# Merging token stages and attention runs of the two halves of the tokens in a four-block transformer kernel

## What was changed

Between attentions 0 and 5, each engine's program is built from two sequences of steps, one of the attentions and one of the token stages. Every step has a planned time from a small table of estimated durations (`Plan`), and `together` always emits the step whose planned time is lower. Token stages 1 to 5 now go through all phases of one half before the other half; while attention s works on the second half, token stage s+1 can work on the first, and so on. In hardware each engine still executes its one program in order.

To share PSUM, token work in the merged stretch has two accumulator banks (2 and 3) for products, transposes and values alike, and the exponentials of attentions 1 to 4 take one bank at a time (512 columns) instead of two. The hidden layer, the normed rows and the turned probabilities of top-k have one buffer or bank where they had two. GELU and SiLU no longer read PSUM: the product goes with its bias to the hidden buffer, and one instruction works on four tiles there; tanh-GELU of the last stage stays as it was. In SwiGLU all gate tiles come before the other factor's tiles. VectorE's part of the split moves with the token steps, and weight loads and gating are spread by the plan.

```diff
+TILE_US = 1.75
+PHASE_US = {"proj": 3.6, "residual": 2.5, "norm": 2.5, "spread": 2.5, "down": 14.0, "q": 4.5, "qkv": 11.5}
+UP_US = {"gelu": 19.0, "gelu_tanh": 15.0, "swiglu": 31.0}
+UNIT_US = {"cross": 7.0, "window": 5.5, "topk": 19.0}
+BEGIN_US, END_US, LOAD_US = 6.0, 4.0, 3.0
...
+class Plan:
+
+
+
+
+    def __init__(self):
+        self.token, self.attention = {}, {}
+        token_free = attention_free = 0.0
+        done = {(0, 0): 0.0, (0, 1): 6.0}
+        for s in MIDDLE:
+            length = sum(phase_us(ph) for ph in phases_of(TOKEN_STAGES[s]))
+            for c in range(2):
+                self.token[s, c] = max(token_free, done[s - 1, c])
+                token_free = self.token[s, c] + length
+                if s in UNITS_AT:
+                    kind = ATTENTION[s][0]
+                    units = UNITS * UNIT_US[kind]
+                    if kind == "topk" and c == 1:
+                        start = self.attention[s, 0] + units
+                        assert token_free + LOAD_US < start + BEGIN_US - UNIT_US[kind]
+                    else:
+                        start = max(attention_free, token_free + LOAD_US)
+                    self.attention[s, c] = start
+                    done[s, c] = start + BEGIN_US + units + (UNIT_US[kind] if kind == "topk" and c == 0 else END_US)
+                    attention_free = done[s, c]
+
+    def begin(self, s, c, share):
+        return self.attention[s, c] + BEGIN_US * share if (s, c) in self.attention else 0.0
+
+    def unit(self, s, c, i, share):
+        if (s, c) not in self.attention:
+            return 0.0
+        return self.attention[s, c] + BEGIN_US + UNIT_US[ATTENTION[s][0]] * (i + share)
...
+def together(*lanes):
+
+    due = []
+    for lane in lanes:
+        at = next(lane, None)
+        if at is not None:
+            due.append([at, lane])
+    while due:
+        first = min(range(len(due)), key=lambda n: (due[n][0], n))
+        at = next(due[first][1], None)
+        if at is None:
+            due.pop(first)
+        else:
+            due[first][0] = at
+
...
+            banks = (2, 3) if s in MIDDLE else (2, 3, 0, 1)
+
+            def take(count):
+                for _ in range(count):
+                    bank = banks[len(self.uses) % len(banks)]
+                    self.uses.append((bank, used[bank]))
+                    used[bank] += 1
+                n["lin"] += count
+                return n["lin"] - count
+
+            def number_spread(it):
...
+        h = hidden[:, 0:FT * CW].rearrange("p (m t) -> p m t", m=FT)
+        k_all = bf(hidden).rearrange("p (c u n) -> p c u n", c=2, u=UNITS)
+        k_spare = hidden[:, FT * CW:2 * FT * CW].rearrange("p (u n) -> p u n", u=UNITS)[:, :, HG * SP // 2:]
...
-        xn_words = take(2 * 4 * D)
-        xn = [w.rearrange("p (t d) -> p t d", t=4) for w in carve(xn_words, 4 * D, 4 * D)]
+        xn_words = take(4 * D)
+        xn = xn_words.rearrange("p (t d) -> p t d", t=4)
         NPR = 4
         SPLITS = 4
-        probs = carve(take(2 * 2 * CW), 2 * CW, 2 * CW) + carve(xn_words, 2 * CW, 2 * CW)
-
-        probs_cross = probs + [k_all[:, u, N:N + 4 * CW].bitcast(F32) for u in range(2)]
-
-        x32_words = take(2 * CW)
-        x32 = carve(x32_words, CW, CW)
-        o_raw = x32[0]
+        probs_words = take(3 * 2 * CW)
+        probs = carve(probs_words, 2 * CW, 2 * CW, 2 * CW) + [xn_words]
+
+        probs_cross = carve(probs_words, *[CW] * 6)
...
+                if kind == "up":
+                    _, _, bname, how = it["spec"]
+                    for m in range(FT):
+                        yield tile_at(it, m)
+                        n = it["lin"] + m
+                        act.wait_ge(lin_full, n + 1)
+                        func = ACT.Gelu_apprx_tanh if how == "gelu_tanh" else ACT.Identity
+                        nc.scalar.activation(h[:, m, 0:W], ps[:, bank(n), 0:W], func, bias=bias_col(bname, m)).then_inc(bank_free(n), 1)
+                        if m % 4 == 3 and how != "gelu_tanh":
+                            yield tile_at(it, m) + 0.1
+                            wait_emptied(act, n - 1)
+                            wait_emptied(act, n)
+                            batch = h[:, m - 3:m + 1, 0:W]
+                            nc.scalar.activation(batch, batch, ACT.Gelu if how == "gelu" else ACT.Silu)\
+                                .then_inc(hidden_ready if how == "gelu" else gate_ready, 1)
+                if kind in ("q", "qkv"):
...
+                dst = ps[:, PS_EXP + n % 2, :]
+                if kind == "window":
+                    at = first_query(a, p) + e * P
+                    for j in range(HG):
+                        last = nc.tensor.matmul(dst[:, j * P:(j + 1) * P], k_cols(a, u, R_ALL, j, at, P),
+                                                qs[0:R_ALL, j, e * P:(e + 1) * P], start=True, stop=True)
+                elif e < E - 1:
+                    for i in range(per_step):
...
+            yield PLAN.end(s, 1, 0.6)
+            dve_normalise(dve, s, halves(a) - 1)
+
+
+
+        def tokens(part, eng, *more):
+            for s in MIDDLE:
+                yield from part(eng, s, *more)
+
+        def attentions(first_end, short, topk, eng):
+
+            if first_end:
+                yield from first_end(eng, 0)
+            for s in UNITS_AT:
+                if ATTENTION[s][0] == "topk" and topk:
+                    yield from topk(eng, s)
+                else:
+                    for c in range(2):
+                        yield from short(eng, s, c)
 
...
-                    tail = pe_attention(pe, s)
+            pe_self(pe, 0, context_piece)
+            together(attentions(pe_self_end, pe_short, pe_topk, pe), tokens(pe_token, pe))
+            pe_self(pe, 5)
+            alone(pe_self_end(pe, 5))
+            alone(pe_token(pe, 6))
+            alone(pe_short(pe, 6, 0))
+            alone(pe_token(pe, 7))
 
```

More of the change, by code:

```diff
@@ L184, in __init__ @@
         self.stages = []
-        self.xt_last_product = []
-        self.h_last_product = []
+        self.xt_done = []
+        self.uses = []
+        used = [0] * 8
         for s, st in enumerate(TOKEN_STAGES):
             chunks = CHUNKS[s]
[L189 to L192, removed]
-            else:
[L194 to L202, removed]
-            items = []
[L204 to L266, removed]
@@ new lines, in __init__ @@
+            phases = phases_of(st)
+            if s == 0:
+                turns = [(c, t - c) for t in range(len(phases) + len(chunks) - 1) for c in range(len(chunks))]
+            else:
+                turns = [(c, t) for c in range(len(chunks)) for t in range(len(phases))]
+            items = []
+            for c, t in turns:
+                if not 0 <= t < len(phases):
+                    continue
+                ph = phases[t]
+                at = PLAN.token.get((s, c), 0.0) + sum(phase_us(x) for x in phases[:t])
+                items.append(dict(kind=ph[0], spec=ph, c=c, t0=chunks[c][0], nt=chunks[c][1], w=chunks[c][1] * P, at=at, us=phase_us(ph),
+                                  norm=phases[t + 1][1] if ph[0] in ("proj", "down") else None))
@@ L508, in bias_col_head_last, with bank, bank_free, wait_emptied @@
             return bias_cols_hl[:, c:c + 1]
[L510 to L516, removed]
+        def bank(n):
+            return order.uses[n][0]
+        def bank_free(n):
+            return lin_free[bank(n)]
+        def wait_emptied(eng, n):
+            eng.wait_ge(bank_free(n), order.uses[n][1] + 1)
+        def lin_wait(pe, n):
+            if order.uses[n][1]:
+                pe.wait_ge(bank_free(n), order.uses[n][1])
+        def uses_until(s, c):
+            return max(it.get("values", it["lin"] + len(it["tiles"]) - 1) + (it["nt"] // 2 if "values" in it else 1)
+                       for it in order.stages[s] if it["kind"] in ("q", "qkv") and it["c"] <= c)
+        def token_banks_free(eng, s, c):
+            for b in range(4):
+                count = sum(bank_ == b for bank_, _ in order.uses[:uses_until(s, c)])
+                if count:
+                    eng.wait_ge(lin_free[b], count)
+            if s == 0:
+                eng.wait_ge(kc_hi_ready, KC_TILES)
+                eng.wait_ge(vc_ready, 2 * len(KV))
+        def lin_end(s, kind=None):
+            ends = [it["lin"] + {"proj": 2, "down": 2, "spread": KT}.get(it["kind"], 0) for it in order.stages[s]
+                    if "lin" in it and it["kind"] in ((kind,) if kind else ("proj", "down", "spread"))]
+            if not kind:
+                ends += [uses_until(s, len(CHUNKS[s]) - 1)] if TOKEN_STAGES[s]["out"] else []
+            return max(ends)
+        def out_item(s, c):
+            return next(it for it in order.stages[s] if it["kind"] in ("q", "qkv") and it["c"] == c)
+        def splits_until(s, c):
+            it = out_item(s, c)
+            return it["split"] + len(it["tiles"])
         def wait_stored(sp, uses):
@@ L614, in half_tiles @@
```

(117 more changed lines are left out.)

1774 lines of the change are left out of this document (944 added, 830 removed).

## The computation

```python
# block 0
x = x + self_attention(x)
x = x + cross_attention(x, context)              # 154 context rows, masked
x = x + gelu(x @ fc1) @ fc2                      # 256 -> 1024 -> 256
# block 1
x = x + window_attention(x)                      # windows of 128, rolled by 64
x = x + topk_cross_attention(x, context)         # softmax over the 16 largest scores
x = x + (silu(x @ m1[:, :1024]) * (x @ m1[:, 1024:])) @ m2
# block 2
x = x + cross_attention(x, context)
# block 3
x = x + self_attention(x)
x = x + cross_attention(x, context)
x = x + gelu_tanh(x @ W_mlp1) @ W_mlp2
```

## Baseline

| | before |
|---|---|
| median of 3 runs | 1119.5 us |
| the profiled execution's own time | 1109.18 us |
| its span, slowest core (cores 1074.1 to 1107.4) | 1107.4 us |
| PE busy | 963.6 us (87%), 5536 matmuls |
| DVE busy | 654.1 us (59%) |
| ACT busy | 527.2 us (48%) |
| POOL busy | 260.3 us (24%) |
| mean granted clock of the profiled cores | 0.866 to 0.901 |

### Its profile

How to read it: one execution, slowest core, us unless ns; L and a number is a source line. 1 busy time by engine, 2 the same in 40 slices (tenths; PEclk the granted TensorE clock), 3 DMA queues, 4 the chain that set the end, 5 groups by cost and what they waited for, 6 DMA issues and landing times.

```text
span 1107.4 us, 16568 instructions; the slowest of 8 cores (1074.1 to 1107.4 us)
## 1 busy us (share of the span) xinstructions
PE 963.6 (87%) x5536; PEld 471.6 (43%) x5536; DVE 654.1 (59%) x1916; ACT 527.2 (48%) x926; POOL 260.3 (24%) x324
## 2 busy tenths in 40 slices
PE   4888999999977799977879999999999798899577
PEld 2532233332422366655534444454646234434235
DVE  6987788884464331465488979942113665674321
ACT  2525566667534531435467857831111365347232
POOL 5412805300110330212143325612000111210020
PEclk9879899999978899968868959978888689889757
DMA  7563302000066000296032010000000420550110
GB/s 243 166 152 112 34 23 83 8 1 1 14 178 130 20 1 0 70 229 193 10 110 62 26 44 2 2 1 0 1 0 15 134 69 4 169 141 2 43 34 10
DMA packets 46663, 70.17 MB, mean 63 GB/s; under 512 B 13930, under 2 KB 35058, under 8 KB 45810
## 3 DMA queue, kind: packets, MB, share of 16 engines
q1 hardware_dynamic: 45346, 68.81, 23.0%
q10 hardware_dynamic: 1232, 0.30, 0.1%
HBM read 52.46 MB, written 14.62 MB: 61 GB/s over the span
## 4 chain that ended last, share of the span: by engine, by line
PE 60%; DVE 16%; issue 8%; DMA 6%; ACT 5%; SPq 3%; POOL 1%; ACTq 0%; DVEq 0%; POOLq 0%
PE ps L737 9%; PE ps L719 9%; PE ps L1288 7%; PE ps L1365 6%; PE ps L1323 5%; DMA work<-work 4%; PE ps L749 3%; PE ps L1404 3%; DVE work L1844 2%; DVE work L1841 2%; PE ps L1615 2%; PE ps L1616 2%; SPq L1055 2%; ACT work L1705 2%; PE ps L1537 2%
## 5 line engine op out<-in xcount | busy, mean ns | idle before, releaser
L1705 ACT ACTIVATE work<-ps 128x1024 f32<-128x1024 f32 (+1 forms) x232 | 222.0, 982 | 165.7 <-PE ps L1365 54.1
L1841 DVE TENSOR_REDUCE work<-ps 128x1 f32<-128x512 f32 x320 | 212.4, 689 | 44.4 <-PE ps L1288 42.5
L1288 PE MATMUL ps<-work 96*128 96x512 bf16 x320 | 132.6, 419 | 9.3 <-DVE work L1841 7.9
L643 POOL TENSOR_TENSOR work<-work,minus_half 128x2 f32<-128x2 f32 (+1 forms) x36 | 27.2, 756 | 439.7 <-DVE work L855 439.7
L737 PE MATMUL ps<-work,weights 128*128 128x512 f32 (+1 forms) x224 | 104.4, 633 | 2.7 <-ACT work L778 2.7
L1844 DVE TENSOR_REDUCE work<-ps 128x2 f32<-128x308 f32 x144 | 62.5, 475 | 60.6 <-PE ps L1293 58.2
L1323 PE MATMUL ps<-work 98*128 98x512 bf16 x256 | 78.4, 388 | 4.9 <-DMA work<-work 3.4
L881 DVE TENSOR_TENSOR x<-x,ps 128x512 f32<-128x512 f32 (+1 forms) x34 | 21.7, 638 | 102.9 <-PE ps L719 102.6
L1365 PE MATMUL ps<-work,v_ones 128*32 128x256 f32 (+1 forms) x960 | 80.5, 409 | 0.6 <-ACT work L1705 0.6
L1288 PEld LDWEIGHTS ps<-work 96*128 96x128 bf16 x320 | 31.2, 98 | 103.9 <-DVE work L1841 77.5
L1254 POOL TENSOR_TENSOR work<-work 128x308 f32<-128x308 f32 x64 | 53.6, 837 | 92.7 <-ACT work L1758 77.0
(11 more groups left out here) (136 smaller groups left out, 1594.6 us busy)
## 6 DMA issues: line engine op xcount, KB each, us to landing
q_parts<-work SPq DMA_DIRECT2D x20, 384.0 KB, 2.8
work<-q_parts SPq DMA_DIRECT2D x37, 192.0 KB, 3.5
work<-q_parts SPq DMA_DIRECT2D x37, 128.0 KB, 3.3
k_parts<-work SPq DMA_DIRECT2D x12, 384.0 KB, 2.6
work<-k_parts SPq DMA_DIRECT2D x24, 192.0 KB, 3.5
work<-k_parts SPq DMA_DIRECT2D x24, 128.0 KB, 3.3
work<-q_parts SPq DMA_DIRECT2D x37, 64.0 KB, 3.1
weights<-in_L_xcond_w_ada SPq DMA_DIRECT2D x1, 2304.0 KB, 8.8
```

Of the source, the lines that this page charges most:

```text
L1288: last = nc.tensor.matmul(dst, qs[0:R_PAIRS, j, t * P:(t + 1) * P], k_cols(a, u, R_PAIRS, j, kh * CW, CW), start=True, stop=True)
L1705: nc.scalar.activation(dst, src, ACT.Exp, scale=SCALE).then_inc(exp_done, 1)
L1841: ins_ = nc.vector.tensor_reduce(rows_max[:, j, t, kh:kh + 1], src, AX.X, ALU.max)
```

## Timing with the edit

Change in run time: +16.1%.

The changed kernel takes 1298.6 us (median of 4 runs, 1292.05 to 1339.38) against 1119.5 us before: 1.161 times the time, 95% interval 1.152 to 1.170. The forecast was 1070.5 us.

What follows compares the result with a forecast made beforehand. The prediction took TensorE as nearly the bound between attentions 0 and 5, busy 477.9 of 539.0 us. It summed 1119.5 - 37 (idle filled) - 13 (clock) + 1 (later starts, fewer buffers) = 1070.5 us, range 1015 to 1115.

Steps and rivals of the forecast that it cites:

- later starts: In the first and last token stages, with fewer buffers for normed rows and hidden values: estimated cost 1 us.
- 60% of the idle 61.1 us filled: Five stretches between attentions 0 and 5: one half's matmuls fill the other's waits, winning 37 us of TensorE idle time.
- A mean of about 0.87: TensorE's clock in those stretches rises from a mean of 0.847, so busy time becomes 465 us, another 13 us won.
- The warning on dense work: Merged stretch granted only 0.81, as the second MLP stage: 404.7 becomes 500 us, 22 us more, most of 37 us gone.
- The extra passes should hide: ScalarE's extra passes for GELU and SiLU cost nothing, as it is busy under a third of both MLP stages.
- The way to the other side: Wrong planned times leave idle time as before and clock falls to 0.81: about 1142 us; slower by over 2% had chance 0.08.

## Afterwards

### Why the prediction was wrong

**The main cause.** What was given up to make room for the overlap costs some 170 us, and the overlap returns nothing. With the overlap taken out of the plan and all else as in the change, the kernel took 1285.2 us, 170 us over the kernel before (1115.2 us beside it) and 13 us under the merged one, which is not clear of the difference between the chips that they ran on. The forecast had put 1 us for "later starts" and fewer buffers in its sum, and nothing for token stages that work on one half alone or for attentions cut in two. This is the term that failed. Its parts, given back one after another in the unmerged kernel:

- the two banks per part and the old step order in top-k: about 55 us (1285 to about 1230), the parts of this edit not told apart;
- the two halves in turn by phase instead of one behind the other: 43 us (to 1187.0), of which up to 10 us may be the chip's; in the traces the token stages became 69 us shorter and the attentions 15 us longer;
- four accumulator banks instead of two: 20 us (to 1166.6);
- GELU and SiLU read straight from PSUM: 6 us (to 1160.2), within the measurement's uncertainty; in the traces 4.2 us, in the GELU stage.

The 50 us or so that remain lie in the cross, window and last self attention. More banks for the exponentials did not shorten them (1160.5 us). The traces show two pieces: each cross attention now starts twice, 12.2 us of the 13.1 us by which the second one grew on one core, and the last self attention waits some 12 us for keys instead of 2 us; SyncE issues 24 loads before it issues their last store, whose data is ready 11 us earlier. No run tested either, and the rest stays open. Nor was the overlap tried with the banks given back, so what is shown is that it wins nothing in the program that was built.

**"60% of the idle 61.1 us filled."** The forecast let matmuls of one half fill 37 us of the other's waits. TensorE's idle time between attentions 0 and 5 rose from 79 to 192 us instead. Two things were missed. First, the change takes the work of the other half away from the token stages before it offers them an attention instead. Before, the MLP stage paused TensorE for 3.0 us in 79.9, because the second half's products stood in the first half's chain of add, statistics, power, norm, transpose and copy. With one half alone that chain stands bare, 9.3 us behind the first projection. Second, the attention doesn't fill it: the unmerged kernel idles 167 us in the stretch and the merged one 192. When each engine has one order, a step that waits on one lane holds the other lane's ready steps behind it on five engines; in the first overlapped window TensorE paused 22.6 of 103 us. That this fixed order is the reason is the reading of the traces and of two negative tests: planned durations nearer to the measured ones gave 1316.9 us, and taking top-k out of the overlap gave 1297.7 us. No run shows it by itself.

**"A mean of about 0.87" for the clock.** The forecast took 13 us off for it. The clock fell from 0.885 to 0.793 in the stretch (medians of the cores), and the same matmuls took 69 us more. The forecast reckoned with filled pauses, and there were more of them. On core 4 the GELU stage had clock 1.00 before, with 3.0 us of pauses in 91.2, and 0.90 in the unmerged kernel with one half behind the other, with 23.6 us in 125.5. Top-k in the unmerged kernel had 0.67 with 30.6 us of pauses, and 0.85 with 15.3 us once its banks and step order were put back. That fuller stages have the higher clock agrees with the Trainium skill, TensorE: Matmul & The Clock Gate, section "What's actually happening": the reduced clock is the default, and activity lifts it.

**The warning on dense work**, that a fuller stretch might be granted only 0.81, had the right sign and the wrong reason. The 33.87 us for 64 matmuls at clock 0.81 that it stood on is from core 4, and only cores 4 and 5 show that level; in the same execution core 0 ran that stage in 108.1 us at 0.99. In the changed kernel no core shows that level. Each is at half clock (1.2 GHz) for 413 to 468 us of its span and at full clock (2.4 GHz) for the rest; before it was 212 to 266 us, and on cores 4 and 5 another 157 us at 0.81. The level, 0.8125, agrees with the same page of the Trainium skill, section "Seeing it yourself", which has a limiter that takes a whole die to 13/16 when three of its cores run dense matmuls. Here the measurement differs in one point: two cores of that die show it and two do not.

**"The extra passes should hide."** In part. With two banks and no overlap, TensorE stopped 4.6 us for the first batch of four GELU tiles, of which 1.28 us was a table load and 1.91 us the batch. With four banks, reading PSUM directly made the GELU stage 4.2 us shorter and the SiLU stage no shorter. ScalarE's low busy share said nothing of this, as it is a wait in the loop between two engines. The table load's length agrees with the Trainium skill, ScalarE activation tables: per-element evaluation and per-set limits, section "What a function is on this engine" (1283 ns between two sets).

**The way to the other side**, 1142 us, in which wrong planned times win nothing and the clock falls to 0.81, kept the idle time of before and took only the clock down. That the idle time itself could more than double was not considered, and so the range ended at 1115 us.

### What to carry to other kernels

Price a merge of two lanes by what it takes away first: every bank and buffer that becomes single, every stretch of work that used to cover another's latency, and every pipeline that now has to start twice. Look whether the stage it breaks up was already full (here 3.0 us of pauses in 80). A quick test is the new program with the overlap planned away: if it is already far slower than the old kernel, the overlap has all of that to win back before it wins anything, and with fixed orders on five engines it may win nothing.

### What the runs showed of the hardware

- A pause costs more than itself. In top-k, with its banks and step order put back, 15 us less of pauses came with 38 us less of busy time for the same matmuls, as the granted clock rose from 0.67 to 0.85.
- On one die, in one stage of the kernel before, two cores were granted 0.81 and took 128.4 and 128.9 us, the other two 108.1 and 108.6 us. The kernel's slowest core was one of the first two (1107.4 us).
- In the first cross attention, an 8 KB DMA of row maxima, issued while queries, keys and weights are loaded, took 7 to 18.5 us in the chain of waits.
- SyncE issued 24 loads one behind another in 15 us. A store of keys, whose data was ready 11 us before its turn, stood behind them.
